# Softplus of a state-space layer: one ScalarE function in place of five steps and sums, and rows written out

## The edit

ScalarE's own Softplus writes `dt` straight from the PSUM bank. The four scratch tiles, four ACT steps, the DVE step and two of the three POOL steps of each tile are gone; POOL keeps `dtx = dt * xc`, now in row 0 as well, where DVE had made it. Softplus has a table of its own, which ACT loads ahead of it, and the table of Exp again afterwards. The spacing of three slots between the tiles of `dt` (`DT_GAP`) is dropped, and POOL takes its part four slots after the fill. The device loop over rows 1 to 6 is written out.

```diff
@@ -25,7 +25,7 @@
 DRIVES = 8
 PAIR_WORK = 2.0
 CARRIED = 1.0
-DT_GAP = 3
+DT_GAP = 0
 NORM_GAP = {"norm_x1": (2, 3), "norm_in": (4, 3)}
 LN_EPS = 1e-5
 SCALE = 1.0 / 127.0
@@ -75,8 +75,8 @@
 LAGS = {
     "sp": {"": (4, {"gate": 0, "z": 0, "down_proj": 6})},
     "act": {"": (4, {"conv_bwd": 2, "norm_x1": 2, "x_t": 2, "conv_fwd": 2, "z": 2})},
-    "dve": {"stats": (0, {}), "": (2, {"gate": 0, "up_proj": 0, "dt_fwd": 4, "dt_bwd": 4})},
-    "pool": {"sum": (6, {}), "dt": (8, {}), "": (10, {})},
+    "dve": {"stats": (0, {}), "": (2, {"gate": 0, "up_proj": 0})},
+    "pool": {"": (4, {})},
 }
 
 PAIRED = {("z", k, HERE): ("z", k + 1, HERE) for k in range(0, T, 2)}
@@ -84,6 +84,7 @@
 PAIRED |= {("conv_bwd", j, HERE): ("conv_bwd", j + 1, HERE) for j in range(0, J, 2)}
 PAIRED |= {("gate_proj", i, TAIL): ("gate_proj", i + 1, TAIL) for i in range(0, H, 2)}
 ON_VECTOR = ("out_proj", "down_proj", "up_proj")
+TABLES = {"exp": "natural_log_exp_and_others", "softplus": "softplus"}
 LAYERNORMS = ("in", "attn", "x1", "ffn")
 STATS = ("norm_in", "norm_x1", "out_proj", "down_proj")
 
@@ -249,9 +250,8 @@
 
     pieces(Row(0), STARTING)
     iteration(Row(0), FIRST, True)
-    with eng.Fori(0, (BATCH - 2) // 2) as i:
-        iteration(Row(1, i, 2), LATER, True)
-        iteration(Row(2, i, 2), LATER, True)
+    for number in range(1, BATCH - 1):
+        iteration(Row(number), LATER, True)
     iteration(Row(BATCH - 1), LATER, False)
     drain(Row(BATCH - 1))
     pieces(Row(BATCH - 1), ENDING)
@@ -300,10 +300,6 @@
         xc = sb("xc", [P, 2, J, L])
         proj = sb("proj", [PROJ + 1, 2, L])
         c_nat = sb("c_nat", [P, 2, 2, T, N_STATE])
-        sp_e = sb("sp_e", [P, L])
-        sp_log = sb("sp_log", [P, L])
-        sp_w = sb("sp_w", [P, L])
-        sp_relu = sb("sp_relu", [P, L])
         dt = sb("dt", [P, 2, J, L])
         dtx = sb("dtx", [P, 2, J, L])
         b_wide = sb("b_wide", [P, RING, L])
@@ -338,8 +334,7 @@
         b_stored = [sem(f"b_stored{r}") for r in range(2)]
         bank_filled = sem("bank_filled")
         bank_emptied = [sem(f"bank_emptied{k}") for k in range(2)]
-        correction_made, exp_made, log_made, one_plus_made = map(sem, ("correction_made", "exp_made", "log_made", "one_plus_made"))
-        softplus_summed, dt_made, dtx_made = map(sem, ("softplus_summed", "dt_made", "dtx_made"))
+        dtx_made = sem("dtx_made")
         gated = sem("gated")
 
         ln = {k: {e: sem(f"ln_{k}_{e}") for e in ("stats", "mean", "log", "rstd", *(("normed",) if k in ("in", "x1") else ("scaled",)))}
@@ -357,27 +352,6 @@
                 elif uses:
 
                     eng.wait_ge(bank_emptied[k], max(uses, key=lambda f: f.number).emptied())
-
-        def softplus(eng, row, name, arg, part):
-
-            r = int(name == "dt_bwd")
-            made = row.count(2 * J, J * r + arg + 1)
-            if part == "sum":
-
-                eng.wait_ge(log_made, made)
-                eng.tensor_tensor(sp_log[:, :], sp_log[:, :], sp_relu[:, :], ALU.add).then_inc(softplus_summed, 1)
-            elif part == "dt":
-
-                eng.wait_ge(softplus_summed, made)
-                eng.wait_ge(correction_made, made)
-
-                wait(eng, decay_made, row.count(SLOTS, -SLOTS + SLOTS // 2 * (r + 1) - J + arg + 1))
-                eng.tensor_tensor(dt[:, r, arg, :], sp_log[:, :], sp_w[:, :], ALU.subtract).then_inc(dt_made, 1)
-            else:
-
-                wait(eng, drive_made, row.count(SLOTS, -SLOTS + SLOTS // 2 * (r + 1) - J + arg + 1))
-                eng.wait_ge(dt_made, made)
-                eng.tensor_tensor(dtx[:, r, arg, :], dt[:, r, arg, :], xc[:, r, arg, :], ALU.mult).then_inc(dtx_made, 1)
 
         block = ctx.enter_context(nc.Block())
 
@@ -491,8 +465,12 @@
                                    b_wide[:, step % RING, :].unsqueeze(1).broadcast_to([P, 2, L]), ALU.mult).then_inc(drive_made, 2)
 
             def piece(row, name, arg, part):
-                if name in ("dt_fwd", "dt_bwd") and not (row.first() and name == "dt_fwd"):
-                    softplus(pool, row, name, arg, part)
+                if name in ("dt_fwd", "dt_bwd"):
+                    r = int(name == "dt_bwd")
+                    emptied(pool, row, (name, arg))
+
+                    wait(pool, drive_made, row.count(SLOTS, -SLOTS + SLOTS // 2 * (r + 1) - J + arg + 1))
+                    pool.tensor_tensor(dtx[:, r, arg, :], dt[:, r, arg, :], xc[:, r, arg, :], ALU.mult).then_inc(dtx_made, 1)
 
             walk(pool, "pool", unit, piece, lambda row: None)
 
@@ -506,8 +484,8 @@
 
             def use_table(which):
 
-                if which == "exp" and table[0] != "exp":
-                    act.preload_act_table_set("natural_log_exp_and_others")
+                if which != table[0] and which in TABLES:
+                    act.preload_act_table_set(TABLES[which])
                 table[0] = which
 
             def unit(row, slot):
@@ -515,7 +493,7 @@
                 step, j = divmod(slot, J)
                 r, n = divmod(step, N_STATE)
                 if n == 0:
-                    act.wait_ge(dt_made, row.count(2 * J, J * r + j + 1))
+                    emptied(act, row, ("dt_bwd" if r else "dt_fwd", j))
                 if slot == 0 and row.i is None and row.number == 0:
                     act.wait_ge(a_made, 1)
 
@@ -576,19 +554,12 @@
                     act.activation(acc[:, row.parity, arg, :], BANK(f), ACT.Copy).then_inc(done, 1)
                 elif name in ("dt_fwd", "dt_bwd"):
                     r = int(name == "dt_bwd")
-                    made = row.count(2 * J, J * r + arg + 1)
-                    use_table("exp")
-
-
-                    wait(act, dt_made, row.count(2 * J, J * r + arg))
-                    f, done = read_bank(row, name, arg)
-                    act.activation(sp_relu[:, :], BANK(f), ACT.Relu)
-                    act.activation(sp_e[:, :], BANK(f), ACT.Abs).then_inc(done, 1)
-                    act.wait_ge(done, f.emptied())
-                    act.activation(sp_e[:, :], sp_e[:, :], ACT.Exp, scale=-1.0).then_inc(exp_made, 1)
-                    act.wait_ge(exp_made, made)
-                    act.activation(sp_w[:, :], sp_e[:, :], ACT.Copy, bias=1.0).then_inc(one_plus_made, 1)
-                    act.activation(sp_log[:, :], sp_e[:, :], ACT.Ln, bias=1.0).then_inc(log_made, 1)
+                    use_table("softplus")
+
+                    wait(act, decay_made, row.count(SLOTS, -SLOTS + SLOTS // 2 * (r + 1) - J + arg + 1))
+                    wait(act, dtx_made, row.count(2 * J, -2 * J + J * r + arg + 1))
+                    f, done = read_bank(row, name, arg)
+                    act.activation(dt[:, r, arg, :], BANK(f), ACT.Softplus).then_inc(done, 1)
                 elif name == "z":
 
                     wait(act, gated, row.count(T, 0))
@@ -828,16 +799,6 @@
                     dve.wait_ge(acc_made, first_row_sums[0])
                     dve.tensor_tensor(acc[:, 0, arg, :], acc[:, 0, arg, :], BANK(f), ALU.add).then_inc(bank_emptied[f.bank], 1)
                     dve.wait_ge(bank_emptied[f.bank], f.emptied())
-                elif name in ("dt_fwd", "dt_bwd"):
-                    r = int(name == "dt_bwd")
-                    made = row.count(2 * J, J * r + arg + 1)
-
-                    dve.wait_ge(one_plus_made, made)
-                    dve.scalar_tensor_tensor(out=sp_w[:, :], in0=sp_w[:, :], scalar=1.0, in1=sp_e[:, :], op0=ALU.subtract, op1=ALU.subtract
-                                             ).then_inc(correction_made, 1)
-                    if row.first() and r == 0:
-                        for step in ("sum", "dt", ""):
-                            softplus(dve, row, name, arg, step)
                 elif name == "gate":
                     emptied(dve, row, *[("z", t) for t in range(T)])
                     dve.wait_ge(acc_made, row.count(SLOTS, SLOTS))
```

## The program it belongs to

```python
def _branch(x_in, z, conv_w, conv_b, xp_w, dt_w, dt_b, A_log, Dp):      # once forward, once on the flipped row
    xc = _causal_conv_silu(x_in, conv_w, conv_b)
    proj = xc @ xp_w.T
    dt, Bm, Cm = jnp.split(proj, [DT_RANK, DT_RANK + D_STATE], axis=-1)
    dt = jax.nn.softplus(dt @ dt_w.T + dt_b)
    return _ssm_scan(xc, dt, -jnp.exp(A_log), Bm, Cm, Dp, z)
# _ssm_scan, for each position t and each of the 16 states n:
#   h = exp(dt_t * A) * h + (dt_t * x_t) * B_t ;  y = sum_n h * C_t + D * x_t ;  result y * silu(z)
# the layer: x = x + layernorm(ssm(layernorm(x))) ; x = x + layernorm(ffn(layernorm(x)))
# u: 8 rows x 512 positions x 256; inner width 512, 16 states, rank of dt 64, hidden width of the ffn 768
```

## Where the time went without the edit

| | us |
|---|---|
| time, median of 3 runs | 2202.61 (2201.52 to 2203.44) |
| the profiled execution: its own time / its span | 2200.45 / 2198.7 |
| DVE busy | 2087.9 (95%) |
| PE busy | 1644.4 (75%) |
| POOL busy | 1425.1 (65%) |
| ACT busy | 1238.7 (56%) |
| DVE busy in the stretch from 600 to 860 | 254.14 of 260 |
| one `drive` of a pair on POOL (line 490), mean | 2.360 |
| one addition to `acc` on DVE (line 778), mean | 0.732 |
| POOL in the softplus: lines 368, 375, 380, 60 of each | 76.3, 76.0, 76.4 |

### Its profile

The page is one execution under the profiler, slowest core; times in us unless marked ns, Lnnn a source line. Parts: engine busy times, 40 slices in busy tenths (PEclk is TensorE's granted clock), DMA queues, the critical chain, the costliest instruction groups (busy, mean ns, idle before and its releaser), DMA issues. The chain is left out here.

```text
span 2198.7 us, 26220 instructions
## 1 busy us (share of the span) xinstructions
PE 1644.4 (75%) x6976; PEld 1010.8 (46%) x6976; DVE 2087.9 (95%) x2239; ACT 1238.7 (56%) x1908; POOL 1425.1 (65%) x704
## 2 busy tenths in 40 slices
PE   7768667787777877778777887777877787777557
PEld 2344454444544445454444545445454454544444
DVE  4999999999999999999999999999999999999983
ACT  3656745647555574645756476473756648464321
POOL 0686965867757676576857667567775867658630
PEclk9879868989988999789988898989998989979558
DMA  3111111011111111011110111101111110101100
GB/s 115 48 34 36 34 54 34 29 45 35 54 29 39 39 41 49 24 34 44 47 41 25 49 32 44 43 25 48 35 49 34 30 48 30 49 24 39 43 15 10
DMA packets 55601, 86.73 MB, mean 39 GB/s; under 512 B 7954, under 2 KB 21522, under 8 KB 55444
## 3 DMA queue, kind: packets, MB, share of 16 engines
q1 hardware_dynamic: 55444, 84.92, 12.7%
HBM read 80.18 MB, written 4.72 MB: 39 GB/s over the span
## 5 line engine op out<-in xcount | busy, mean ns | idle before, releaser
L490 POOL TENSOR_TENSOR drive<-dtx,b_wide 128x1024 f32<-128x1024 f32 x512 | 1204.8, 2360 | 501.6 <-DVE h L754 438.6
L754 DVE TENSOR_TENSOR_SCAN h<-decay,drive 128x1024 f32<-128x1024 f32 x512 | 1166.4, 2278 | 4.7 <-DVE decay L744 0.9
L524 ACT ACTIVATE decay<-dt,a_neg 128x511 f32<-128x511 f32 x1024 | 662.8, 680 | 674.4 <-DVE h L754 668.1
L618 PE MATMUL h_t<-ident,h 128*128 128x128 f32 x4096 | 688.9, 307 | 420.0 <-DVE acc L778 399.8
L618 PEld LDWEIGHTS h_t<-ident,h 128*128 128x128 f32 x4096 | 514.7, 156 | 784.8 <-DVE acc L778 488.7
L778 DVE SCALAR_TENSOR_TENSOR acc<-h_t,c_nat,acc 128x512 f32<-128x512 f32 x1020 | 705.5, 732 | 8.6 <-PE h_t L618 8.3
L656 PE MATMUL banks<-wide,conv_diag 128*128 128x512 f32 x512 | 252.4, 613 | 9.2 <-ACT xc L561 6.5
L368 POOL TENSOR_TENSOR sp_log<-sp_log,sp_relu 128x512 f32<-128x512 f32 x60 | 76.3, 1272 | 113.4 <-ACT sp_log L591 113.4
L656 PEld LDWEIGHTS banks<-wide,conv_diag 128*128 128x128 f32 x512 | 92.2, 198 | 92.7 <-issue 76.3
L375 POOL TENSOR_TENSOR dt<-sp_log,sp_w 128x512 f32<-128x512 f32 x60 | 76.0, 1267 | 74.2 <-issue 39.1
L656 PE MATMUL banks<-normed_t,w_up 128*128 128x512 f32 x192 | 110.6, 699 | 14.4 <-ACT wide L604 13.2
(11 more groups left out here) (82 smaller groups left out, 1229.0 us busy)
## 6 DMA issues: line engine op xcount, KB each, us to landing
b_wide<-b_rows SPq DMA_DIRECT2D x256, 256.0 KB, 3.2
x<-in_u SPq DMA_DIRECT2D x16, 512.0 KB, 4.8
out<-x SPq DMA_DIRECT2D x16, 256.0 KB, 2.3
w_in<-in_in_proj_w SPq DMA_DIRECT2D x1, 1024.0 KB, 6.0
acc<-in_w_gate SPq DMA_DIRECT2D x1, 768.0 KB, 6.2
acc<-in_w_up SPq DMA_DIRECT2D x1, 768.0 KB, 7.7
h<-in_w_down SPq DMA_DIRECT2D x1, 768.0 KB, 9.2
w_out<-in_out_proj_w SPq DMA_DIRECT2D x1, 512.0 KB
```

The costliest lines, as they stand in the source:

```text
L490: pool.tensor_tensor(drive[:, at:at + 2, :], dtx[:, r, j:j + 2, :], b_wide[:, step % RING, :].unsqueeze(1).broadcast_to([P, 2, L]), ALU.mu ...
L524: act.activation(decay[:, slot % RING, lo:lo + L - 1], dt[:, r, j, lo:lo + L - 1], ACT.Exp, scale=a_neg[:, r, j, n:n + 1]).then_inc(decay_ ...
L618: last = pe.transpose(h_t[:, number % 2, j * P:(j + 1) * P], h[:, step % 2, j, t * P:(t + 1) * P], ident[:, :])
L754: dve.tensor_tensor_scan(pair(h[:, step % 2], j), pair(decay, bank), pair(drive, slot % DRIVES), 0.0, ALU.mult, ALU.add).then_inc(scan_mad ...
```

## Timing with the edit

Faster: a run takes 2.5% less time than it did.

The kernel after takes 2146.49 us (median of four runs, 2145.57 to 2147.70) where the kernel before, run beside it, takes 2203.03 us. The ratio is 0.9745, with a 95% interval of 0.9730 to 0.9759: 56.5 us less. The forecast was 2127 us with 2106 to 2156.

A forecast was written before the change was run, and what follows sets the result against it. VectorE, busy 95% of the span, was taken as the bound: 75.3 us of steps off it plus about 8 us of idle time make 83 us, against 8 us allowed for new waits. Forecast 2127 us, range 2106 to 2156 us.

The forecast's parts named there:

- What leaves VectorE leaves the time, 75.3 us: VectorE loses 64 correction steps, 67.0 us, and row 0's three other steps per tile, 8.3 us; the time falls as much.
- as long as the other engines keep ahead: Condition on VectorE's saving: the other engines stay ahead of it; ScalarE's ring of four decays leaves it a pair ahead.
- GpSimd loses about 152 us and isn't needed: On GpSimd (POOL): it loses about 152 us of work, which the forecast did not need for its gain.
- A block of 3.2 us fits; one joined with a Silu just fits: ScalarE's softplus step with up to two table loads, 3.2 us, fits between decays; with a Silu and load, about 5 us.
- The start gives 5 to 10 us of idle time: Row 0's start: of VectorE's 25.9 us idle before the correction, 5 to 10 us saved as the later chains go.
- Writing the rows out costs nothing: Loop over rows: writing it out should cost nothing, as VectorE shows no idle at a loop's turn.
- the 8 us of idle time saved: Term for VectorE's idle time at row 0's start, about 8 us, added to 75.3 to make 83 us.
- the 8 us of new waits: Allowance against the gain: 8 us for new waits, since TensorE gets less time for the same fills.
- The way to a slower kernel: Softplus blocks bunch with Silu loads; each of 64 tiles puts two loads on the scan's path: 164 us, about 2284; slower 0.06.

## Looking back

### Why the prediction was right, and where it was not

The direction held, and 2146.5 us lies inside 2106 to 2156 us, but 19.5 us above the 2127 us forecast. The main cause is that VectorE, busy 95% of the time, and GpSimd, whose running instructions hold up some of VectorE's steps, no longer work on `dt` (GpSimd keeps one step of three): with these steps gone and ScalarE's five kept, the rows written out and the `dt` fills at their new places, the kernel took 2163.2 us where the written-out old kernel took 2192.3, a ratio of 0.9822 against 0.9958, 30 of the 56.5 us. ScalarE's single Softplus step gave 17 us more, the written-out rows 9 us. So the hit was luck in part: taken apart in this order, 26 of the 56.5 us came from two parts for which the forecast had no gain, and the part for which it had 75 us gave 30, GpSimd's relief included.

"What leaves VectorE leaves the time, 75.3 us" was right in kind and wrong as a sum. VectorE's busy time fell by 68.5 us. Its instructions overlap by some 0.08 us in the trace, so that 64 steps of 1.047 us were about 62 us of its time and not 67; normalising x grew by 8.1 us, while gating shrank by 4.8. More than that, the rule "as long as the other engines keep ahead" did not hold: with the correction alone taken out the kernel took 2196.0 us, no less than the 2192.3 us of the written-out kernel it was taken from. Scans then waited 21.9 us instead of 3.6, and normalising x took 43.1 us instead of 13.0, since GpSimd, no longer waiting for the correction, was busy during it. The scans waited for ScalarE: behind its five steps, a Silu and two table loads it began a pair of decays at 803.61 us in both kernels, in the row traced, and the scan started at 805.00 us in both, after a correction of 2.13 us in the one and an idle 1.97 us in the other.

"GpSimd loses about 152 us and isn't needed" is the step that failed worst, though it failed to the gain's side. The reading rule that time taken from another engine moves the end only if VectorE waited for that engine falls with it: a relieved engine can also shorten VectorE's own steps. With GpSimd's two steps put back on spare tiles the new kernel took 2180.8 us, 34 us more. VectorE's normalising grew from 21.1 to 37.8 us and its gating from 26.5 to 34.9. A VectorE step with two inputs in SBUF waited until GpSimd's running instruction had ended: put back on spare tiles at each tile of `dt`, it ended 0.55 us after that end in all 54 cases in which it met one, took 0.68 to 2.80 us and made the kernel 77 us slower, while a step of the same 0.68 us that reads one tensor was never stretched and cost 21 us. The mean of 1.047 us for the correction, against 0.69 us for like steps in row 0 with GpSimd idle, was the sign of it in the rows of the old kernel.

"A block of 3.2 us fits; one joined with a Silu just fits" failed. With Relu in place of Softplus, and so without 100 loads, the kernel took 2124.3 us: the loads cost 22 us, where 8 us had been allowed for all new waits. About 12 of them are VectorE's idle time and 9 its normalising, which ran 12.0 us without the loads and 21.1 with them. The argument counted ScalarE's own time between decays, and left out that the load also stands between a filled PSUM bank and its release: in the row traced TensorE waited 2.18 us for the bank, its next fill came late, and ScalarE, which takes its work in order, waited 3.30 us for that fill ahead of the decays.

"The start gives 5 to 10 us of idle time" failed: VectorE's wait for row 0's first tile was 25.9 us before (four waits) and is 25.8 us now, for the first decay and the first drive. The first scan starts 10.6 us earlier (50.11 against 60.67 us), but that is the sixteen VectorE steps of row 0, about 11 us, which stood in the 75.3 us already.

"Writing the rows out costs nothing" was short by a gain: written out alone, the kernel took 2192.3 us, 9 us less. ScalarE stood 2.37 us at a turn of the loop with nothing to wait for, and VectorE waited 2.60 and 2.69 us for its decays there. The forecast looked for idle time of VectorE at the turn and did not see these two waits.

The sum by its terms: 75.3 us forecast off VectorE became 68.5; the 8 us of idle time saved and the 8 us of new waits became 13.8 us more idle time in all. 68.5 - 13.8 = 54.7 us, the difference of the two profiled spans. The way to a slower kernel, all 64 tiles' loads on the scan's path for 164 us, was real in kind; the loads cost 22 us.

What stays open: the 30 us of VectorE and GpSimd are not divided between the two, for the parts don't add up (the correction alone gives nothing, either engine's work put back costs 34 to 77 us), and they include the closer spacing of the `dt` fills and GpSimd's earlier place, which were not run by themselves. With the new places kept, GpSimd's two steps alone took back 34 us, so the places do not make the gain by themselves. That such steps wait for GpSimd is shown by where they end; why the normalising, which reads one tensor, waits too and the statistics of one tensor do not, no run here tells. Some 4 of the 9 us of the loop were not traced either.

### What to carry to other kernels

The busy time of a step on the bounding engine is not what its removal gives: look which steps of that engine run long beside another engine (the old kernel's correction had a median of 0.68 us and a longest of 2.15), and ask what the freed engines will then collide with. A function that needs its own table cost 22 us here, on an engine busy 57% of the time, in part because its load stood between a filled bank and its release; count the load into the time for which the bank is held. Before calling a wait in front of an engine with no named releaser harmless, set the timelines of its feeders beside it.

### What the runs showed of the hardware

A VectorE step with two inputs in SBUF (128x512) took 0.68 us with GpSimd idle and up to 2.80 us beside it, ending 0.55 us after GpSimd's instruction each time; a normalising step of 128x256 with one input, 0.40 us at best, took 1.35 us (median) with GpSimd running without a gap. The scan, which reads one operand from PSUM and one from SBUF, stayed between 2.255 and 2.291 us over all 512, and bn_stats between 0.675 and 0.695 us, at the same GpSimd load of 60%. GpSimd's own drives took 2.36 us in the mean, but 2.78 to 2.83 us in the 40 cases in which they started behind a waiting VectorE step with two inputs in SBUF. A table load took 1.283 us each time. At the two turns of the device loop ScalarE stood 2.37 and 2.46 us.
